# Ten buffers for result rows, last loads ahead of stores, no bank wait for the first four sums, and tile 5's root on GpSimd

**Profile.** The page is one execution under the profiler, slowest core; times in us unless marked ns, Lnnn a source line. Parts: engine busy times, 40 slices in busy tenths (PEclk is TensorE's granted clock), DMA queues, the critical chain, the costliest instruction groups (busy, mean ns, idle before and its releaser), DMA issues. The chain is left out here.

```text
span 514.3 us, 11179 instructions
## 1 busy us (share of the span) xinstructions
PE 449.9 (87%) x2842; PEld 350.8 (68%) x2842; DVE 346.4 (67%) x1562; ACT 335.8 (65%) x870; POOL 299.7 (58%) x331
## 2 busy tenths in 40 slices
PE   4869999999999988789798997789999999999591
PEld 3546766666666666577697886668888888776250
DVE  5454689898988989764767773345544468778772
ACT  3645777777777776464575665457677777777454
POOL 4100003777676766575677777777766577767232
PEclk9987999999999999888998999899999999999986
DMA  3663112333333222586465676567776587882472
GB/s 111 135 225 108 62 36 84 94 97 99 93 99 95 74 78 75 149 256 189 119 173 162 172 196 187 145 189 220 226 203 198 165 275 250 293 293 74 163 246 102
DMA packets 58228, 79.81 MB, mean 155 GB/s; under 512 B 11182, under 2 KB 37803, under 8 KB 58166
## 3 DMA queue, kind: packets, MB, share of 16 engines
q1 hardware_dynamic: 49516, 62.17, 42.1%
q0 software_dynamic: 8640, 16.93, 9.4%
q10 hardware_dynamic: 10, 0.00, 0.0%
HBM read 47.85 MB, written 25.84 MB: 143 GB/s over the span
## 5 line engine op out<-in xcount | busy, mean ns | idle before, releaser
L598 POOL DMA_INDIRECT ys<-yp,xp x142 | 143.0, 1007 | 59.4 <-issue 37.6
L591 POOL DMA_INDIRECT xs<-x,place_i x128 | 124.5, 973 | 58.4 <-issue 23.3
L672 ACT ACTIVATE hT<-pu,bu 16x32 f32<-16x32 f32 x256 | 78.6, 307 | 60.5 <-PE pu L1369 56.2
L663 ACT ACTIVATE hid<-z 128x512 f32<-128x512 f32 x103 | 64.7, 628 | 68.3 <-DVE z L1096 68.3
L1369 PEld LDWEIGHTS pu<-hT,aT 128*66 128x66 f32 x512 | 54.2, 140 | 57.7 <-ACT hT L672 52.1
L1369 PE MATMUL pu<-hT,aT 128*66 128x32 f32 x512 | 78.7, 241 | 11.6 <-ACT hT L672 11.3
L579 POOL TENSOR_TENSOR rstd_in<-ve_in,neghalf 128x4 f32<-128x4 f32 x16 | 16.4, 1026 | 66.6 <-DVE ve_in L806 66.5
L1091 DVE SCALAR_TENSOR_TENSOR z<-p,wp,t3a 128x256 f32<-128x256 f32 x52 | 25.1, 483 | 41.6 <-ACT t3a L651 36.0
L1315 PE MATMUL py<-wp,hid 128*128 128x128 f32 x208 | 43.5, 291 | 7.9 <-DVE yp L1117 5.0
L1308 PE MATMUL ph<-xpT,wp 128*128 128x256 f32 x142 | 43.6, 389 | 6.2 <-DVE z L1096 6.1
L1315 PEld LDWEIGHTS py<-wp,hid 128*128 128x128 f32 x208 | 33.4, 194 | 18.2 <-DVE yp L1117 8.9
(11 more groups left out here) (294 smaller groups left out, 1061.7 us busy)
## 6 DMA issues: line engine op xcount, KB each, us to landing
wp<-packed SPq DMA_DIRECT2D x71, 320.0 KB, 3.5
xp<-xs SPq DMA_DIRECT2D x71, 130.0 KB, 2.9
weights<-ys SPq DMA_DIRECT2D x16, 512.0 KB, 5.0
xt<-in_L_attn_x SPq DMA_DIRECT2D x16, 256.0 KB, 3.1
x<-x SPq DMA_DIRECT2D x16, 256.0 KB, 2.7
packed<-weights SPq DMA_DIRECT2D x1, 2560.0 KB, 8.6
ys<-yp,xp POOLq DMA_INDIRECT x142
yb<-x SPq DMA_DIRECT2D x16, 128.0 KB, 2.8
```

Of the source, the lines that this page charges most:

```text
L591: g.indirect_dma_start(out=xs[:, :], out_offset=bass.IndirectOffsetOnAxis(ap=place_i[b % NB][:, c, t * Q + q:t * Q + q + 1], axis=0), in_= ...
L598: g.indirect_dma_start(out=ys[:, :], out_offset=bass.IndirectOffsetOnAxis(ap=xp[j % NX][:, h, DEST:DEST + 1].bitcast(int32), axis=0), in_= ...
L663: nc.scalar.activation(hid[u % NH][:, :], z[u % 2][:, :], ACT.Silu).then_inc(hid_ready, 1)
L672: nc.scalar.activation(hT[k % 2][0:N, c], pu[k % 2][0:N, c], ACT.Tanh, bias=bu[:, 0:1]).then_inc(h_ready, 1)
```

**Old kernel.**

| what | value |
|---|---|
| time, median of 3 runs | 516.27 us (514.13 to 516.61) |
| profiled execution: time, span | 516.03 us, 514.3 us |
| PE busy | 449.9 us (87%) |
| DVE busy | 346.4 us (67%) |
| ACT busy | 335.8 us (65%) |
| POOL busy | 299.7 us (58%) |
| DMA, mean | 155 GB/s |

**Task.**

```python
def _layernorm(x, axis=-1, eps=1e-05):
    m = jnp.mean(x, axis=axis, keepdims=True)
    v = jnp.var(x, axis=axis, keepdims=True)
    return (x - m) / jnp.sqrt(v + eps)
...
    # _L0_attn_ref: 32 sequences, 256 steps, 16 states
    def step(h, u_t):
        h = jnp.tanh(h @ A.T + u_t)
        return (h, h)
    _, H = jax.lax.scan(step, h0, jnp.swapaxes(u, 0, 1))
    H = jnp.swapaxes(H, 0, 1)
    out = jnp.einsum('bsn,dn->bsd', H, Wo) + bo
    gate = jax.nn.sigmoid(jnp.einsum('bsd,ed->bse', xn, Wg) + bg)
    return out * gate + residual
...
    # _L0_ffn_ref: E = 8 experts, K = 2 of them per token, H = 176
    _, idx = lax.top_k(biased, K)
    ...
    h = jax.nn.silu((jnp.einsum('td,edh->teh', xf, w1) + b1) * (jnp.einsum('td,edh->teh', xf, w3) + b3))
    oe = jnp.einsum('teh,ehd->ted', h, w2) + b2
    y = jnp.einsum('te,ted->td', rw, oe)
    z = _expert(xf, sw1, sb1, sw3, sb3, sw2, sb2)
    return (y + z).reshape(shape)
...
    x = _layernorm(x + _L0_attn_ref(x, ...), axis=-1)
    x = _layernorm(x + _L0_ffn_ref(x, ...), axis=-1)
    return x
```

**Patch.** Five more buffers for result rows lie in x1's place, so there are ten. Tiles 5 to 9 are loaded right behind the last page's load, once x1's first five tile slots are free; the loads of tiles 10 to 15 stand in pairs ahead of the stores of tiles 3, 4 and 5, and tile 3's store stands behind the last page. There is a fourth buffer for normalized rows (x1r[1]). The folds of tiles 6 to 9 wait for no normalization; from tile 10 on the wait is what it was. Tile 5's root moves from VectorE's Newton steps to GpSimd, and its later steps move two slots ahead in part.

```diff
-    NX, NW, NH, NY, NT, NE, NL, NG, NS, NP, NB = 10, 7, 3, 5, 5, 8, 5, 3, 3, 3, 4
+    NX, NW, NH, NY, NT, NE, NL, NG, NS, NP, NB = 10, 7, 3, 5, 5, 8, 10, 3, 3, 3, 4
+    NYL, NYN = 5, 4
...
+    END_OF_ALL = 10 ** 6
...
+    ROOTS = SOON - 1
+    SUM_TURN = dict(root0=END_OF_ALL, root1=END_OF_ALL, root2=END_OF_ALL, rstd=4, scale=6, norm0=7, norm1=8, store=9)
...
     def sum_slot(k, what):
-        if what == "load" and SOON <= k < EARLY:
-            return SUM_AT[k - NL] + 5
+
+        if what == "load" and NYL <= k < EARLY:
+            return max(LOAD_AT[-1] + 1, sum_slot(NYL - 1, "load")) + k - NYL
         if what == "load" and k >= EARLY:
-            return SUM_AT[k - NL] + 6
+            return sum_slot((k - EARLY) // 2 + 3, "store") - 1
+        if what == "store" and k == 3:
+            return max(SUM_AT[k] + SUM_SOON[what], STORED[1] + 2)
+        if k == ROOTS and what in SUM_TURN:
+            return SUM_AT[k] + SUM_TURN[what]
...
-            "p (q c d) -> p q c d", q=Q, c=2) for i in range(NL)]
+            "p (q c d) -> p q c d", q=Q, c=2) for i in range(NYL)]
+
+        yl += [x1[:, 0:5 * 2 * Q, :].rearrange("p r f -> p (r f)")[:, i * 2 * TOK:(i + 1) * 2 * TOK].rearrange(
+            "p (q c d) -> p q c d", q=Q, c=2) for i in range(NL - NYL)]
...
-        yo, yn = xt[0:4], [xt[4], xn, x1r[0]]
+        yo, yn = xt[0:4], [xt[4], xn, x1r[0], x1r[1]]
...
-            return turn - SOON if w == "out" else turn
+            return turn - ROOTS if w == "out" else turn
...
+                    if k == NYL:
+                        for b in range(group_of(8), group_of(12) + 1):
+                            sp.wait_ge(xs_scattered[b], scattered(b))
+                        sp.wait_ge(evacuated, SHARED_UNIT[12, 0] + 1)
+                        for tile in range(max(8, APART), 13):
+                            sp.wait_ge(half_kept[tile % NE], 16 * kept_of(tile))
...
-                            wait(act, out_stored[i % 3], 16 * (i // 3))
+                            wait(act, out_stored[i % NYN], 16 * (i // NYN))
...
-                wait(pe, normed["out"], i - 3)
+                if i - 4 >= SOON:
+                    pe.wait_ge(normed["out"], i - 3)
```

More of the change, by code:

```diff
@@ L400, in rnn_gate_moe_block @@
         po_ps = sem("po_ps")
-        out_stored = [sem(f"out_stored{i}") for i in range(3)]
+        out_stored = [sem(f"out_stored{i}") for i in range(NYN)]
         consts_set = sem("consts_set")
@@ L537, in _ @@
                     sp.wait_ge(normed["out"], i + 1)
-                    sp.dma_start(ov[k], yn[i % 3][:, :, :].rearrange("p q d -> p (q d)")).then_inc(out_stored[i % 3], 16)
+                    sp.dma_start(ov[k], yn[i % NYN][:, :, :].rearrange("p q d -> p (q d)")).then_inc(out_stored[i % NYN], 16)
                 k = event("second", n)
@@ L544, in _ @@
                         sp.dma_start(yb[k][:, HALF:Q, :], x1_rows(k, 0)[:, HALF:Q, :]).then_inc(half_kept[k % NE], 16)
-            for i in range(3):
-                sp.wait_ge(out_stored[i], 16 * len(range(i, TILES, 3)))
+            for i in range(NYN):
+                sp.wait_ge(out_stored[i], 16 * len(range(i, TILES, NYN)))
         @block.gpsimd
@@ L722, in _ @@
                         if h == 0:
-                            wait(act, out_stored[i % 3], 16 * (i // 3))
+                            wait(act, out_stored[i % NYN], 16 * (i // NYN))
                         for q in (2 * h, 2 * h + 1):
-                            normalize("out", i, lambda q: summed_rows(i, q), yn[i % 3], (q,))
+                            normalize("out", i, lambda q: summed_rows(i, q), yn[i % NYN], (q,))
         @block.vector
```

**Estimate beforehand.** No throughput bound: TensorE's sums alternate with a chain of moments, root and normalization. Six folds, 11.7 us from 486.2, end at 497.9 instead of 503.1: 5.2 us less, 3.3 if slow; 4.3 taken off gives 512.0 us, range 510.0 to 514.6.

**After the run.** Faster: a run takes 0.82% less time than it did.

| what | before | after |
|---|---|---|
| time, median of 20 runs each | 515.08 us (512.95 to 519.26) | 511.94 us (508.19 to 516.47) |
| ratio after / before | | 0.9918, 95% interval 0.9894 to 0.9942 |
| profiled execution: time, span | 516.03 us, 514.3 us | 508.87 us, 507.1 us |

The account below looks back on a forecast made before the run.

Parts of the forecast that it names:

- tile 10's fold at 486.2 us: TensorE's sums: first fold with a real wait, for tile 6's normalization; predicted to start near 486.2 us.
- The rule behind the sum: TensorE from tile 10 on: six folds of three pairs at 0.65 us, 11.7 us, ending at 497.9 instead of 503.1.
- the two waits of TensorE (1.90 and 3.67 us): Waits before tile 8's and 9's folds for normalizations; without them both would fold right behind tile 7, by about 483.5 us.
- the root a microsecond on top: Tile 5's root on GpSimd: puts both shifts, traced at 484.45 us, a microsecond earlier, so tile 10's fold starts near 486.2.
- whom tile 9 waited for: Tile 9's fold on TensorE: said to have waited 3.67 us for tile 6's normalization, though nothing occupied its bank.
- a return at full pace: TensorE after idling from 483.5 to 486.2 us: pairs at 0.65 us, the last fold ending 5.2 us sooner.
- a slow one: TensorE slow again after idling from 483.5 to 486.2 us: two tiles lose some 2 us, 3.3 us of gain stay.
- ScalarE's 4.15 us wait for a store: ScalarE's wait, removed by the fourth output buffer; said to lie beside the folds, so not added to the gain.
- late loads would cap the gain: Tile 15's load, issued at 495.65 us, would otherwise cap the gain; the early loads remove that.
- The six loads: Said unable to begin before 476.92 us, when the last scatters are in; landing late beside stores, they could give 517.5 us.

**Why the prediction was right in its time, and wrong in what earned it.**

The main cause: tile 5's root moved from VectorE's Newton steps to GpSimd. Moved alone it brings the end of the sums 3.58 us nearer in the trace (from 40.24 to 36.66 us behind the start of tile 6's fold) and makes the kernel 0.5% faster (ratio 0.9949, 0.9918 to 0.9980). The change without it keeps 1.58 of 4.82 us, with a ratio of 0.9978 (0.9946 to 1.0010) against 0.9918 (0.9894 to 0.9942) for the whole.

1. **Range and time.** The prediction was 512.0 us in a range of 510.0 to 514.6, 4.3 us below the 516.27 us of three runs of the kernel before; measured were 511.94 us. That the time fits so closely is partly luck: over 20 runs the kernel before took 515.08 us, and the gain is 4.2 us by the ratio and 3.1 us by the medians. The prediction summed tile 10's fold at 486.2 us in the time of the trace before, and the end of the last at 497.9. With the 2.38 us added by which that trace had fallen behind before the sums, the new trace has 484.10 + 2.38 = 486.48 us and 495.95 + 2.38 = 498.33 us. The rule behind the sum held: tile 10's fold is the first with a real wait, it waits for tile 6's normalization, and from there on six tiles of three pairs of products at 0.65 us set the end (11.85 us, summed as 11.7).

2. **Failed: which part earned it.** The prediction began with the two waits of TensorE (1.90 and 3.67 us) and gave the root a microsecond on top, so by its sum the waits alone would have been worth some 4.2 of 5.2 us. Taken away alone, the waits give nothing: ratio 0.9996, the end at 40.25 us. Put back into the finished kernel they cost 1.24 us. The step that failed is that the idle time shown in front of an instruction was read as what removing its wait is worth. Tile 10's fold stood behind two limits, each counted from the start of tile 6's fold. One was the late fold of tile 9, which ended at 16.28 us. The other was tile 6's normalization, which the Newton root held back until 13.82 us. Removing the first moves tile 10's fold only to the second (13.98 us) and makes the pause before it 4.61 us. These 2.30 us were then lost again: 1.07 us because tile 10 folded in 3.66 us instead of 2.59, and the rest where tile 12's fold waited 1.38 us behind a store. The root was sized too small: in the finished kernel it brings tile 10's fold from 13.97 to 12.42 us, 1.55 us instead of one, and the end 3.24 us nearer.

3. **Failed: whom tile 9 waited for.** The prediction named tile 6's normalization. The wait counts finished normalizations, six of them for tile 9, and so it is tile 5's that ends it: the releaser in the row of tile 9's fold (3.67 <-ACT x1r) is the output buffer of tile 5. That is why the root of tile 5 works with the waits in place as well. Moved alone, it lets tile 9's fold start at 11.69 us instead of 13.23 (1.54 us); tile 9 and tile 10 then fold at full pace, 2.01 instead of 3.05 us and 1.93 instead of 2.59 (another 1.70 us). What the move to GpSimd and the earlier slots of tile 5's later steps each gave was not tried apart; tile 6's shift, whose slot stayed, came 1.04 us sooner after the whole change, and tile 5's 1.56 us.

4. **Half right: the pause and TensorE's pace.** The prediction took a value about halfway between a return at full pace (5.2 us gained) and a slow one (3.3 us) after a pause of 2.7 us. After the change the pause was 3.04 us and the pace full. In the two kernels with the root on VectorE and no waits the pauses were 4.61 and 4.60 us, and tile 10 took 3.66 and 3.70 us instead of 2.01, about 1.7 us lost. This is much of what the root is worth. In all four profiled kernels with the Newton root TensorE folded tile 9 or 10, or both, wholly or in part at half pace; in none of the four with the root on GpSimd did it. The length of the pause alone does not decide this: of four kernels that paused 1.9 us before tile 8, two came back at half pace (among them the root moved alone) and two at full. With one execution of each kernel, how often this happens is not known.

5. **Too simple: buffers and loads.** That ScalarE's 4.15 us wait for a store lies beside the folds was true only while the folds were late. With the waits alone removed, a wait of 4.17 us for a store held back tile 8's normalization and with it tile 12's fold by 1.38 us. That late loads would cap the gain was right, and small: with the waits removed and the root moved, but without buffers and early loads, the end came 0.78 us later. Tile 14's fold started 0.30 us late because of its rows. Tile 15's started another 0.25 us after TensorE was free for it, behind tile 11's normalization, which had waited 1.24 us for an output buffer. The six loads did not have to wait until 476.92 us either: after the change the first two were issued at 473.25, which is 475.63 in the time of the trace before, and no fold waited for rows. Alone, buffers and loads gave 0.33 us in the trace and a ratio of 1.0003.

The parts do not add: 3.58 + 0 + 0.33 is 3.9, and the whole is 4.82. On top of the root (36.66 us), removing the waits gives 0.46 us, buffers and loads give nothing, and both together give 1.24. The trace shows that both the late rows and the output buffer have a part in the 0.78 us; the fourth output buffer and the early loads were not tried apart.

**What to carry to other kernels.**

Before a wait is priced by the idle time in front of it, look for the next limit of the same instruction and for what the instruction behind it will then wait for. A chain of small steps on a shared engine (here the eight Newton steps of 0.15 to 0.20 us among the moments of later tiles) can be the true limit of a big idle gap on another. Moving a load or adding a buffer pays only once the consumer comes early enough to meet it, so judge such parts together with what speeds the consumer up.

**What the runs showed of the hardware.**

The same pause did not always bring the same pace. Two kernels with the same order of sums, the root moved alone and the change with the waits put back, both paused before tile 8 (1.90 and 1.89 us). The first came back at half pace, the second at full. The kernel before came back from the same pause (1.90 us) at full pace, and the one with buffers and loads alone (1.90 us) at half. The granted clock of the first two from 484 to 488 us (start and end of the stretch, its length, busy us and instructions of each engine, then the granted clock, DMA share and GB/s), first for the root moved alone:

```profile
484.00:488.00 4.00, 3.81 (x6) 1.55 (x6) 2.06 (x14) 2.36 (x7) 1.68 (x2) 0.57 0.60 200
```

and for the change with the waits put back:

```profile
484.00:488.00 4.00, 2.17 (x6) 1.06 (x6) 3.65 (x23) 2.16 (x7) 1.97 (x2) 1.00 0.98 369
```

0.57 is almost the lower of TensorE's two levels, 1.2 GHz, for the whole stretch; 1.00 is 2.4 GHz. The end of the sums was the same in both, 36.66 us, because the slow tile was not the one that anything waited for. The Trainium skill (TensorE: Matmul & The Clock Gate, section "What's actually happening") says that the engine runs at half clock unless its own activity releases it, and that the number of slow matmuls at the start of one and the same kernel varies from run to run. These two traces show the like behind a pause late in a kernel: 0.57 and 1.00, in two kernels that differ up to there only in loads, one store and buffers.

The scatter of the timed runs, which is larger than what the parts differ by, goes with the clock: of the 20 runs after the change the fastest (508.19 us) had a mean granted clock of 0.976, one of the slowest (514.34 us) 0.956. The start of tile 6's fold lay between 471.55 and 476.84 us in the eight profiled executions, though the work before it is the same but for the place of some loads. It was latest, 476.54 and 476.84 us, in the two whose granted clock from 200 to 260 us was 0.83; at 0.91 it lay between 472.89 and 474.06 (three kernels), at 0.94 between 471.55 and 472.44 (three). After the change, with its fold at 471.68, that clock was 0.94:

```profile
200.00:260.00 60.00, 50.24 (x326) 41.73 (x325) 40.62 (x183) 32.10 (x81) 38.33 (x42) 0.94 0.59 173
```

So parts of 1 to 4 us were told apart by distances inside the traces. Each such distance is of one execution and holds the pace that TensorE had there; the timed ratios agree with them within their intervals.
